# Attention scores on quarters of the array, silu experts, and gates made one turn earlier

### Which function is being tuned?

```python
# first attention: 16 heads of 8, 4 query sets share one k and v
att = jnp.einsum('bhqd,bhkd->bhqk', q, k) * scale
att = jnp.where(causal, att, -jnp.inf)
y = jnp.einsum('bhqk,bhkd->bhqd', jax.nn.softmax(att, axis=-1), v)
...
# experts: 8 experts, inner width 256, the two best by the router
gate = jnp.minimum(gu[..., :I], LIMIT)          # LIMIT 7.0, ALPHA 1.702
up = jnp.clip(gu[..., I:], -LIMIT, LIMIT)
glu = gate * jax.nn.sigmoid(gate * ALPHA)
act = (up + 1.0) * glu
down = jnp.einsum('tei,eih->teh', act, down_proj) + down_bias
...
# four-bit levels: x and h are quantized in blocks of 16
gate = fp4_linear(x, w_gate)
y = fp4_linear(x, w_up)
h = jax.nn.silu(gate) * y
return fp4_linear(h, w_down)
```

### What was edited?

In the first attention each score product is split by its output rows: four products of 64 rows by 64 columns of the array stand where two of 64 by 128 stood. The masks are four 64-column pieces instead of pieces of 128 and 64 columns; the quarter that causality bans as a whole gets its ban from one more feature of queries and keys. Ahead of each bank TensorE increments a semaphore that nothing waits for. The experts use Silu on ScalarE with the argument scaled by ALPHA, and divide the routing weight by ALPHA; one multiplication on VectorE goes. In the levels stage the gate and up products, and ScalarE's silu, move from the turn after into the turn of their input, directly behind the turning of that input. The lists of `a0` and `f0` are in another order.

```diff
@@ ORDERS: "f0" and "a0" reordered; in "f0" the steps "sigmoid" are gone @@
...
     "f1": [
-        (0, "stats"), (0, "centre"), (1, "in"), (0, "h"), (0, "top"), (1, "hidden"), (0, "unit"), (2, "out"),
-        (1, "top"), (1, "unit"), (2, "finish"), (0, "levels"), (0, "turned"), (1, "levels"), (1, "turned", 0),
+        (0, "stats"), (0, "centre"), (0, "h"), (0, "top"), (1, "hidden"), (0, "unit"), (2, "out"), (1, "top"),
+        (1, "unit"), (2, "finish"), (0, "levels"), (0, "turned"), (0, "in"), (1, "levels"), (1, "turned", 0),
         (1, "turned", 1)],
@@ PairAttention @@
     def pe_masks(self, pe, bank, which, units, at):
 
-        for n, cols in enumerate((slice(0, P), slice(P // 2, P)) if which == 0 else (slice(0, P // 2), slice(0, P))):
+        for n in range(2):
+            cols = slice(64 * n, 64 * n + 64)
             for half in range(2):
                 r = slice(64 * half, 64 * half + 64)
-                out = bank[:, half * 512:(half + 1) * 512].rearrange("p (u k) -> p u k", u=units)[:, :, at + cols.start:at + cols.stop]
-                mm = pe.matmul(out, self.res["half_ident"][r, n, :],
-                               self.res["half_masks"][r, 2 * which + n:2 * which + n + 1, cols].broadcast_to([64, units, cols.stop - cols.start]),
+                out = bank[cols, half * 512:(half + 1) * 512].rearrange("p (u k) -> p u k", u=units)[:, :, at + cols.start:at + cols.stop]
+                mm = pe.matmul(out, self.res["half_ident"][r, n, cols],
+                               self.res["half_masks"][r, 2 * which + n:2 * which + n + 1, cols].broadcast_to([64, units, 64]),
                                start=False, stop=True, skip_group_check=True)
         return mm
+
+    def side(self, pe):
+
+        if self.a.kind != "causal":
+            return P
+        pe.sem_inc(self.quartered, 1)
+        return P // 2
@@ pe_max @@
-        w = nk * P
+        w, side = nk * P, self.side(pe)
...
-                mm = pe.matmul(bank[:, c:c + w], self.qT[slot][r, row + u, qt * P:(qt + 1) * P],
-                               self.kT[slot][r, (row + u) // a.sets, 0:w], start=(u == 0), stop=True, skip_group_check=True)
+                for q in range(0, P, side):
+                    mm = pe.matmul(bank[q:q + side, c:c + w], self.qT[slot][r, row + u, qt * P + q:qt * P + q + side],
+                                   self.kT[slot][r, (row + u) // a.sets, 0:w], start=(u == 0), stop=True, skip_group_check=True)
@@ pe_scores @@
+        side = self.side(pe)
...
-                out = bank[:, half * 512 + u * P:half * 512 + (u + units) * P].rearrange("p (u q) -> p u q", u=units)
-                mm = pe.matmul(out, self.kT[slot][r, head, keys], self.qT[slot][r, 4 * c + u:4 * c + u + units, queries],
-                               start=(u == 0), stop=True, skip_group_check=True)
+                for n in range(0, P, side):
+                    out = bank[n:n + side, half * 512 + u * P:half * 512 + (u + units) * P].rearrange("p (u q) -> p u q", u=units)
+                    mm = pe.matmul(out, self.kT[slot][r, head, keys.start + n:keys.start + n + side],
+                                   self.qT[slot][r, 4 * c + u:4 * c + u + units, queries],
+                                   start=(u == 0), stop=True, skip_group_check=True)
@@ begin_gpsimd, begin_vector @@
+                ins = pool.memset(self.packed_q[t][0:64, :, 6, 3 + t], 1.0)
...
+                ins = dve.memset(self.packed_k[t][64:P, :, 6, 3 + t], BIG)
@@ LevelsFfn @@
-    def shares(self, turn):
-        return (Share(self.gates, turn, {1: 1}), Share(self.ups, turn, {1: 1}), Share(self.turned, turn, {1: QT}),
+    def shares(self, turn, ups_in=0):
+        return (Share(self.gates, turn, {0: 1}), Share(self.ups, turn, {ups_in: 1}), Share(self.turned, turn, {1: QT}),
@@ ExpertsFfn, scalar @@
-            elif kind == "sigmoid":
+            elif kind == "lit":
                 e, = at
                 act.wait_ge(self.gates.free, shorted[e])
-                self.nc.scalar.activation(self.sig[e % self.DEEP][:, :, :], self.short[e % self.DEEP][:, :, :], ACT.Sigmoid,
-                                          bias=self.sig_bias[:, 0:1], scale=-self.ALPHA).then_inc(self.sig_ready, 1)
+                self.deep(act, self.hidden_ready, turn, k, e)
+                self.nc.scalar.activation(self.lit[e % self.DEEP][:, :, :], self.short[e % self.DEEP][:, :, :], ACT.Silu,
+                                          bias=self.lit_bias[:, 0:1], scale=-self.ALPHA).then_inc(self.lit_ready, 1)
@@ ExpertsFfn, vector @@
-            elif kind == "lit":
-                e, = at
-                dve.wait_ge(self.clamped, self.nth(turn, k, e))
-                dve.wait_ge(self.sig_ready, self.nth(turn, k, e))
-                dve.tensor_tensor(self.lit[e % DEEP][:, :, :], self.sig[e % DEEP][:, :, :], self.raised[e % DEEP][:, :, :],
-                                  ALU.mult).then_inc(self.lit_ready, 1)
             elif kind == "hidden":
                 e, = at
+                dve.wait_ge(self.clamped, self.nth(turn, k, e))
                 dve.wait_ge(self.lit_ready, self.nth(turn, k, e))
...
-                dve.scalar_tensor_tensor(out=self.hidden[e % DEEP][:, :, :], in0=self.short[e % DEEP][:, :, :], scalar=self.LIMIT,
-                                         in1=self.lit[e % DEEP][:, :, :], op0=ALU.subtract, op1=ALU.mult).then_inc(self.hidden_ready, 1)
+                dve.tensor_tensor(self.hidden[e % DEEP][:, :, :], self.lit[e % DEEP][:, :, :], self.raised[e % DEEP][:, :, :],
+                                  ALU.mult).then_inc(self.hidden_ready, 1)
```

More of the change, by code:

```diff
@@ L557 @@
     "f0": [
[L558 to L571, removed]
+        (1, "into", 0), (1, "up", 0), (0, "norm"), (1, "into", 1), (1, "gate", 0), (1, "clamp", 0), (0, "xhat"),
@@ new lines @@
+        (1, "up", 1), (1, "gate", 1), (1, "lit", 0), (1, "into", 2), (1, "lit", 1), (2, "down", 6),
+        (2, "combine", 6), (2, "down", 7), (1, "up", 2), (0, "hT"), (1, "hidden", 0), (1, "gate", 2), (1, "into", 3),
+        (1, "gate", 3), (1, "into", 4), (1, "clamp", 1), (0, "modulate"), (2, "combine", 7), (1, "lit", 2),
+        (1, "gate", 4), (1, "up", 3), (2, "finish"), (1, "lit", 3), (1, "lit", 4), (0, "logits"), (1, "hidden", 1),
+        (1, "up", 4), (1, "down", 0), (1, "clamp", 2), (1, "into", 5), (1, "clamp", 3), (1, "hidden", 2),
@@ new lines @@
+        (1, "combine", 0), (1, "down", 1), (1, "into", 6), (0, "logit"), (1, "gate", 5), (0, "places"),
+        (1, "hidden", 3), (0, "odds"), (1, "down", 2), (1, "combine", 1), (0, "weight"), (1, "down", 3),
+        (1, "lit", 5), (0, "weightT"), (1, "up", 5), (1, "gate", 6), (1, "up", 6), (1, "clamp", 4), (1, "hidden", 4),
+        (1, "clamp", 5), (1, "clamp", 6), (1, "combine", 2), (1, "into", 7), (1, "down", 4), (0, "weight_copy"),
+        (1, "lit", 6), (1, "combine", 3), (1, "up", 7), (1, "hidden", 5), (1, "gate", 7), (1, "lit", 7),
@@ L572 @@
+        (1, "hidden", 6), (1, "combine", 4), (1, "clamp", 7), (0, "biases"), (1, "down", 5), (1, "combine", 5),
+        (1, "hidden", 7), (0, "mixed")],
     "a1": [
@@ L606 @@
     "a0": [
[L607 to L626, removed]
@@ L627 @@
-        (1, "max", 1, 14), (2, "values", 21, 1, 13), (2, "values", 22, 1, 14), (2, "drain", 1, 3),
-        (2, "values", 23, 1, 15), (1, "max", 1, 15), (0, "ready"), (1, "parts", 1)],
+        (2, "exp", 0, 0), (1, "max", 0, 0), (0, "norm"), (2, "exp", 0, 1), (3, "turn", 1, 3), (2, "drain", 0, 0),
+        (2, "values", 0, 0, 0), (2, "exp", 0, 2), (1, "max", 0, 1), (2, "values", 1, 0, 1), (2, "maxT", 1),
+        (1, "max", 0, 2), (2, "exp", 0, 3), (3, "outT", 1), (2, "values", 2, 0, 2), (1, "max", 0, 3),
@@ new lines @@
+        (2, "turn", 0, 0), (2, "exp", 0, 4), (2, "spread", 1), (0, "xhat"), (2, "exp", 0, 5), (2, "drain", 0, 1),
+        (1, "max", 0, 4), (3, "out", 1), (2, "values", 3, 0, 3), (0, "hT"), (1, "max", 0, 5), (0, "q", 0),
+        (2, "exp", 0, 6), (2, "values", 4, 0, 4), (0, "mid", 0), (1, "max", 0, 6), (2, "drain", 0, 2),
+        (2, "values", 5, 0, 5), (2, "turn", 0, 1), (1, "max", 0, 7), (2, "exp", 0, 7), (2, "exp", 1, 0),
+        (2, "turn", 0, 2), (1, "parts", 0), (1, "max", 1, 0), (2, "values", 6, 0, 6), (2, "values", 7, 0, 7),
@@ new lines @@
+        (2, "drain", 0, 3), (1, "maxT", 0), (2, "exp", 1, 1), (1, "max", 1, 1), (0, "kv", 0), (2, "values", 8, 1, 0),
+        (2, "exp", 1, 2), (1, "max", 1, 2), (0, "qpack", 0, 0), (2, "exp", 1, 3), (2, "values", 9, 1, 1),
+        (2, "turn", 0, 3), (1, "max", 1, 3), (2, "values", 10, 1, 2), (2, "exp", 1, 4), (0, "kpack", 0),
+        (1, "spread", 0), (2, "exp", 1, 5), (2, "drain", 1, 0), (1, "max", 1, 4), (2, "values", 11, 1, 3),
+        (0, "q", 1), (2, "exp", 1, 6), (1, "max", 1, 5), (0, "mid", 1), (0, "qpack", 0, 1), (2, "values", 12, 1, 4),
@@ new lines @@
+        (2, "outT", 0), (2, "exp", 1, 7), (1, "max", 1, 6), (2, "values", 13, 1, 5), (2, "out", 0), (2, "exp", 1, 8),
```

(56 more changed lines are left out.)

### What did one profiled run look like?

One profiled execution on the slowest core, in us unless ns is written; L12 is line 12 of the kernel. 1 busy time (PEld: TensorE's weight loads), 2 busy tenths in 40 slices (PEclk: granted clock), 3 DMA queues, 4 the chain that ended last, 5 costly groups with the idle time before them and its releaser, 6 DMA issues. The chain is left out here.

```text
span 4207.3 us, 98481 instructions
## 1 busy us (share of the span) xinstructions
PE 3462.6 (82%) x35845; PEld 2418.0 (57%) x35845; DVE 3057.0 (73%) x7163; ACT 2147.7 (51%) x4384; POOL 381.0 (9%) x340
## 2 busy tenths in 40 slices
PE   5899899899899979999974556899779987677776
PEld 3555555555688857676753344566556656444444
DVE  4777777776699956666667767888568876777766
ACT  2566666666577734444443333677337761344431
POOL 1000000000000000000000001333023210100000
PEclk6899999999899979999997777999999998788888
DMA  3000000000100000000000000000000000000000
GB/s 103 3 4 4 4 5 4 5 4 4 37 1 0 0 36 2 2 2 2 2 15 0 0 24 15 1 0 0 14 6 1 0 1 3 17 3 3 3 2 20
DMA packets 30838, 36.64 MB, mean 9 GB/s; under 512 B 14456, under 2 KB 24720, under 8 KB 29200
## 3 DMA queue, kind: packets, MB, share of 16 engines
q1 hardware_dynamic: 30480, 31.55, 2.4%
HBM read 27.39 MB, written 2.18 MB: 7 GB/s over the span
## 5 line engine op out<-in xcount | busy, mean ns | idle before, releaser
L1020 DVE TENSOR_REDUCE a_row_max<-a_to_dve_bank 128x4 f32<-128x1024 f32 (+1 forms) x512 | 625.4, 1221 | 156.1 <-PE a_to_dve_bank L809 140.2
L911 ACT ACTIVATE res_arena<-a_to_act_bank 128x1024 f32<-128x1024 f32 x384 | 385.6, 1024 | 265.8 <-PE a_to_act_bank L809 130.8
L827 PE MATMUL a_to_dve_bank<-a_kT,a_qT 64*128 64x256 bf16 (+1 forms) x2560 | 217.1, 268 | 62.0 <-DVE a_row_max L1020 55.4
L3158 ACT ACTIVATE w_probs<-w_scores_bank,w_shift,w_inverse 128x128 f32<-128x128 f32 x512 | 190.9, 480 | 132.4 <-DVE w_shift L3269 132.1
L1660 ACT ACTIVATE a_probs<-a_scores_bank,a_shift 128x256 f32<-128x256 f32 (+1 forms) x512 | 210.9, 451 | 91.1 <-DVE a_shift L1717 89.5
L865 PE MATMUL a_outs<-res_arena,a_v 128*32 128x128 f32 x6144 | 251.5, 290 | 1.2 <-ACT a_featured L920 0.9
L1670 ACT COPY a_probsT<-a_turned_bank 128x512 f32<-128x512 f32 x192 | 116.4, 606 | 246.1 <-PE a_turned_bank L1584 246.0
L3186 POOL TENSOR_TENSOR w_inverse<-w_total,w_power 128x16 f32<-128x16 f32 x64 | 184.4, 2899 | 440.9 <-DVE w_total L3232 440.9
L846 PE MATMUL a_to_act_bank<-a_qT,a_kT 64*128 64x128 bf16 (+1 forms) x1792 | 207.8, 311 | 16.5 <-issue 11.3
L865 PEld LDWEIGHTS a_outs<-res_arena,a_v 128*32 128x32 f32 x6144 | 155.6, 114 | 83.0 <-issue 59.1
L902 ACT COPY a_qT<-a_to_act_bank 128x2048 bf16<-128x2048 bf16 (+1 forms) x96 | 151.6, 1580 | 61.9 <-PE a_to_act_bank L757 61.9
(11 more groups left out here) (399 smaller groups left out, 8711.0 us busy)
## 6 DMA issues: line engine op xcount, KB each, us to landing
res_gate<-gates SPq DMA_DIRECT2D x8, 1024.0 KB, 7.7
a_qT<-a_maxT SPq DMA_DIRECT2D x192, 8.0 KB
a_qT<-a_maxT SPq DMA_DIRECT2D x192, 2.0 KB
res_arena<-in_L_gate_up SPq DMA_DIRECT2D x1, 2048.0 KB
res_arena<-mod_rows SPq DMA_DIRECT2D x1, 2048.0 KB, 9.0
out<-res_x SPq DMA_DIRECT2D x1, 2048.0 KB, 8.7
cst_wmod<-in_L_wmod SPq DMA_DIRECT2D x4, 384.0 KB, 4.4
res_arena<-in_L_w SPq DMA_DIRECT2D x1, 1536.0 KB, 6.3
```

What stands on the lines that cost most here:

```text
L827: mm = pe.matmul(bank[:, c:c + w], self.qT[slot][r, row + u, qt * P:(qt + 1) * P], self.kT[slot][r, (row + u) // a.sets, 0:w], start=(u == ...
L911: to_act.emptied(self.nc.scalar.activation(self.probs[exps % 4][:, :, :].rearrange("p a q -> p (a q)"), bank[:, :], ACT.Exp, scale=self.a. ...
L1020: to_dve.emptied(dve.tensor_reduce(self.row_max[:, qt, :, row:row + units], bank[:, :].rearrange("p (a u k) -> p a u k", a=2, u=units), AX ...
L3158: ins = self.nc.scalar.activation(self.probs[t][:, c, g, :], scored[:, at_bank:at_bank + P], ACT.Exp, bias=self.shift[:, t, c, g:g + 1], s ...
```

### How fast was the old version?

| what | value |
|---|---|
| median of three runs | 4213.86 us |
| the profiled execution | 4209.13 us, span 4207.3 us |
| TensorE products busy | 3462.6 us (82%), 35845 products |
| weight loads busy | 2418.0 us (57%) |
| VectorE busy | 3057.0 us (73%) |
| ScalarE busy | 2147.7 us (51%) |
| row maximum on VectorE (line 1020) | 625.4 us, 512 of 1221 ns |
| exponentials on ScalarE (line 911) | 385.6 us and 131.1 us, 384 and 128 of 1024 ns |

### What did the forecast say?

The prediction took TensorE to bound the first attention and the experts, with VectorE leading in the levels stage. It summed 4214 - 40 (first attention) - 10 (experts) - 22 (levels) = 4142 us, range 4075 to 4205.

### Did it help?

Faster: a run takes 2.5% less time than it did.

The changed kernel takes 4105.94 us (median of four runs, 4104.08 to 4109.2) against 4212.55 us, a ratio of 0.9751 with a 95% interval of 0.9734 to 0.9768. The profiled execution's span fell from 4207.3 to 4104.2 us.

| stretch, from and to | before, us | after, us | difference |
|---|---|---|---|
| first attention: first row maximum to first hidden product of the experts | 1044.6 | 970.6 | -74.0 |
| experts: first to last hidden product | 378.0 | 375.2 | -2.8 |
| levels: first hidden product to the next attention's first shift | 244.2 | 218.0 | -26.2 |
| all the rest | | | -0.1 |

The account below looks back on a forecast made before the run.

Parts of the forecast that it names:

- A masked score bank would fall from 0.55 us by 0.2 us: First attention: four concurrent 256-column masks take about 0.11 us, not 0.32; 0.2 us off each of 256 banks, 52 us.
- Small quarter products would follow each other only every 0.036 us: First attention: at 0.036 us per quarter product, maximum banks with 12 or 20 products gain nothing or lose; 60 us TensorE work taken.
- Of that, 40 us would reach the end: First attention: of 60 us of TensorE work saved, 40 us shortens the kernel; part becomes waiting on reductions and exponentials.
- Quarters would be what pays in the attention: First attention: shorter masks on quarters save 106 us, against 2816 more products with own weight loads; 60 us TensorE work taken.
- waiting on reductions as the leak: First attention: part of the 60 us TensorE saving becomes waiting on reductions and exponentials, so 40 us reaches the end.
- The marker as the way to slower, at 0.16 us for each bank: First attention: marker before 768 banks stops early weight loading, exposing 0.16 us each, 123 us; about 4282 us; slower chance 0.10.
- Experts: 10 us: Experts: one of three wide VectorE operations per expert goes, but TensorE idles only 3.6 us in 100; at most 14, taken 10.
- Levels: 22 us: Levels stage: VectorE's 27.2 us wait for the up product goes; products now precede the turning of hidden, so 22 us.
- its three terms, 40, 10 and 22 us: Savings forecast for the first attention (40 us), experts (10 us) and levels stage (22 us), subtracted from 4214 us.

### Why was the prediction right in its direction and range and wrong in parts of its sum?

The forecast was 4142 us in a range of 4075 to 4205; the kernel takes 4105.9 us. The main cause of the gain lies in the first attention, 74.0 of the 103.1 us between the two traces, and it has two parts of about the same size. The new order of steps is worth 40.8 us: with the score products of before and the new order the stage took 1003.8 us against 1044.6. Shorter masks are worth 33.6 us: in the new order, with a feature that bans a quarter of each diagonal block and mask pieces of 64 columns, but with score products still on halves of the array (64 rows by 128 columns), it took 970.2 us. The change itself, with products on quarters (64 by 64) and a semaphore increment, the marker, ahead of each bank, took 970.6 us. The third part is the levels stage, 26.2 us by the two traces alone.

- **A masked score bank would fall from 0.55 us by 0.2 us.** Right: 0.35 us, because the masks, four products of 256 columns, take 0.11 us together. The Trainium skill, page "TensorEngine Tiling (Array Packing)", section "Tiling Modes", says that different tiles can run weight loads and products in parallel; the trace agrees, with four products of 512 columns in 0.24 us where two took 0.23.
- **Small quarter products would follow each other only every 0.036 us, so that the banks for the maximum gain nothing or lose, and TensorE saves 60 us.** Wrong, and too low: sixteen score products of 128 columns on quarters took 0.22 us (632.13 to 632.35 us in the trace), 0.014 us each. The 0.036 us had been read from value products on f32; the score products are bf16. Of transposes of 128 columns on the whole array, four on f32 took 0.53 us (621.16 to 621.69) and sixteen on bf16 1.00 us (623.57 to 624.57), 0.13 against 0.06 us each; no run changed the type alone. A bank for the maximum fell from 0.48 to 0.40 us, and TensorE's busy time in the stage from 926.6 to 839.0 us, by 87.6.
- **Of that, 40 us would reach the end, and nothing was set down for the new order of the attention.** The second half of this is the step that failed. The order alone brought 40.8 us. TensorE's wait for the split maxima before it transposes them fell from 27.9 to 8.8 us, and 12.1 us of waiting for VectorE to free the output product's bank went away. Both waits stood in the trace of before; TensorE at 91% busy did not mean that the other 9% could not be had. The first half came close by luck: the new products alone, in the old order, gave 33.3 us, but as 38% of 87.4 us of saved TensorE work and not as two thirds of 60.
- **Quarters would be what pays in the attention.** They add nothing net to the shorter masks: TensorE worked 870.2 us on halves and 839.0 us on quarters, and the stage took 970.2 and 970.6 us. What ate the 31 us is the marker and waiting, and the two overlap. Put on halves, the marker ahead of each of the 768 banks lengthened the stage by 19.4 us, to 989.6 (23 us in the medians), and TensorE's waits for the reduction of the one bank of maxima rose from 50.2 to 58.8 us. From there quarters took 38.5 us off TensorE's busy time, but only 19.0 us off the stage, and those waits rose to 68.1 us. That the length of the reduction binds was shown by halving the columns that VectorE reduces: the stage fell from 970.6 to 895.6 us. That run also freed VectorE for its other steps, so the one bank is the likely but not the only reading. The prediction had named waiting on reductions as the leak, and that was right. The Trainium skill, page "TensorEngine Tiling (Array Packing)", section "Performance Considerations", says that tiling speeds up TensorE but not the emptying of PSUM, which may become the bottleneck after a fourfold speedup; these numbers agree in direction, at a much smaller speedup. What quarters would take without the marker was not tried.
- **The marker as the way to slower, at 0.16 us for each bank.** The marker has a price, but 19.4 us / 768 = 0.025 us, about a sixth of what was feared. The trace shows each marker as an instruction of 0.051 us (the median) in the queue of weight loads; whether the price comes from that alone or from the weight load behind it, as the prediction had it, stays open.
- **Experts: 10 us.** TensorE as the bound was right, the term was not: the stage gave 2.8 us, and none of it is shown to come from the operation that VectorE lost. TensorE was 96.4 of 100 us busy and is 96.5; VectorE's fall from 95.1 to 77.9 was worth nothing, since with silu in the old order the experts took 378.3 us, and 378.0 before. The 2.8 us came only with the new order of the experts, and stage times repeat no closer than about 2 us. Two table loads of 1.28 us in every batch did not lengthen the stage: ScalarE was 83.0 of 100 us busy.
- **Levels: 22 us.** Right, a little low: the stage fell by 26.2 us, with VectorE's wait for the up product down from 27.2 to 4.8 us. The product made earlier did not hold up the turning of hidden enough to show. This rests on the two traces; no run put the levels stage back.

By the traces, then, the order of the attention is 40.8 us that the sum lacked, while its three terms, 40, 10 and 22 us, each missed by 4 to 7 us.

### What carries over to other kernels?

Where every engine takes its steps in one written order and the busiest one is near its bound, price that order as a term of its own: list the waits of the busiest engine that end on another engine's late step, and sum them. Before cutting an engine's work further, ask which loop binds next; here waiting on VectorE's reductions and an extra instruction per bank used up 31 us of saved products. And separate the parts of a bundled change: the shorter masks alone, with fewer instructions and no marker, gave the same time as quarters (4102.1 and 4105.9 us).

### What did the runs show of the hardware?

An increment of a semaphore by TensorE that nothing waits for took 51 ns in the queue of weight loads and cost the kernel about 25 to 30 ns (19.4 us of the stage, 23 us of the median, over 768 of them; the four times of the two kernels compared spread over 22 and 14 us and do not overlap). Sixteen products of 64 rows by 64 columns, each with its own weight load, streamed 128 columns each in 0.22 us, and eight of 64 by 128 took 0.23 us before, so doubling the number of products cost TensorE no time that shows. In the experts the table loads of ScalarE rose from one to 32 in the stage, 41 us in sum, without lengthening it.
